# First tile's attention in an order of its own, two more PSUM banks, spread weight sums; experts through ScalarE's Silu

**Profiler page.** The page is one execution under the profiler, slowest core; times in us unless marked ns, Lnnn a source line. Parts: engine busy times, 40 slices in busy tenths (PEclk is TensorE's granted clock), DMA queues, the critical chain, the costliest instruction groups (busy, mean ns, idle before and its releaser), DMA issues.

```text
span 2971.1 us, 60285 instructions
## 1 busy us (share of the span) xinstructions
PE 2851.0 (96%) x23679; PEld 2313.4 (78%) x23723; DVE 1973.6 (66%) x5695; ACT 1818.5 (61%) x4740; POOL 564.6 (19%) x619
## 2 busy tenths in 40 slices
PE   7899999999999999999999999999999999998883
PEld 6778888888888888888888888888888888865462
DVE  3455766776666676767666676667666677667595
ACT  4466666666676666666676666666667666654141
POOL 0011111111011111111111111111111111111274
PEclk9999999999999999999999999999999999999997
DMA  7301211111101111111101111111100111003188
GB/s 252 98 21 67 71 45 44 41 39 36 36 8 40 39 39 38 38 38 38 33 10 33 37 37 37 37 38 38 33 19 23 37 37 37 21 21 104 40 145 231
DMA packets 127963, 154.15 MB, mean 52 GB/s; under 512 B 16041, under 2 KB 117735, under 8 KB 126880
## 3 DMA queue, kind: packets, MB, share of 16 engines
q1 hardware_dynamic: 111168, 133.53, 14.2%
q0 software_dynamic: 15360, 12.57, 2.8%
q10 hardware_dynamic: 1152, 4.19, 0.3%
HBM read 129.31 MB, written 49.91 MB: 60 GB/s over the span
## 4 chain that ended last, share of the span: by engine, by line
PE 89%; DVE 3%; POOL 2%; DMA 2%; issue 2%; ACT 1%; SPq 0%; POOLq 0%; DVEq 0%
PE psS L687 25%; PE psW L687 19%; PE psC L687 12%; PE psB L687 10%; PE psD L687 9%; PE psW L778 5%; PE psD L959 4%; PE psC L839 1%; PE psB L839 1%; PE psB L710 1%; POOL out_x L1372 1%; PE psC L710 1%; DMA out_x<-wv,wq 1%; POOL out_odd L1372 1%; POOL expert_in L1347 1%
## 5 line engine op out<-in xcount | busy, mean ns | idle before, releaser
L687 PE MATMUL psW<-prTA,cx 128*128 128x256 f32 x2048 | 491.5, 383 | 0.7 <-ACT prTA L1080 0.7
L687 PE MATMUL psS<-cxT,qk 128*128 128x256 f32 x2016 | 485.0, 384 | 0.0
L687 PEld LDWEIGHTS psW<-prTA,cx 128*128 128x128 f32 x2048 | 377.4, 190 | 62.8 <-issue 16.6
L687 PEld LDWEIGHTS psS<-cxT,qk 128*128 128x128 f32 x2016 | 364.2, 191 | 45.0 <-issue 0.5
L1458 DVE TENSOR_REDUCE smA<-psS 128x2 f32<-128x512 f32 x252 | 174.3, 692 | 301.8 <-PE psS L687 298.9
L1305 POOL TENSOR_TENSOR stB<-stB,neg_half 128x1 f32<-128x1 f32 x128 | 70.7, 553 | 1594.1 <-DVE stB L1433 1293.8
L1106 ACT ACTIVATE prA<-psS,smA 128x256 f32<-128x256 f32 x504 | 234.3, 470 | 187.9 <-DVE smA L1458 178.4
L1209 ACT ACTIVATE prD<-prD,smD 128x256 f32<-128x256 f32 x504 | 249.6, 498 | 26.2 <-DVE smD L1652 26.2
L1113 ACT ACTIVATE prA<-prA,smA 128x256 f32<-128x256 f32 x512 | 231.0, 502 | 12.2 <-DVE smA L1469 9.3
L1652 DVE CUSTOM_DVE_ANT_0 prD<-psD,mask_add 128x256 f32<-128x256 f32 x504 | 185.2, 419 | 62.3 <-issue 62.3
L1080 ACT ACTIVATE prTA<-psW 128x512 f32<-128x512 f32 x258 | 153.3, 594 | 96.1 <-PE psW L778 88.3
(11 more groups left out here) (328 smaller groups left out, 6056.8 us busy)
## 6 DMA issues: line engine op xcount, KB each, us to landing
cx<-in_ctx SPq DMA_DIRECT2D x32, 512.0 KB
cxT<-in_ctxT SPq DMA_DIRECT2D x64, 256.0 KB
cxD<-in_ctx SPq DMA_DIRECT2D x32, 512.0 KB, 4.1
cxTD<-in_ctxT SPq DMA_DIRECT2D x64, 256.0 KB, 4.7
expert_in<-in_c_empty_rows SPq DMA_DIRECT2D x32, 289.0 KB, 8.5
mask<-in_mask SPq DMA_DIRECT2D x64, 128.0 KB, 2.7
wq<-expert_in SPq DMA_DIRECT2D x17, 289.0 KB, 3.2
out_odd<-in_c_zero_rows SPq DMA_DIRECT2D x17, 256.0 KB
```

The source lines that it names most:

```text
L687: return pe.matmul(out, lhsT, rhs, start=first, stop=last, **kw)
```

**Starting point.**

| what | value |
|---|---|
| time, median of 3 | 2968.77 us (2968.74 to 2969.77) |
| the profiled execution's own time | 2973.2 us |
| its span | 2971.1 us |
| PE busy | 2851.0 us (96%) |
| DVE busy | 1973.6 us (66%) |
| ACT busy | 1818.5 us (61%) |
| POOL busy | 564.6 us (19%) |
| share of the chain that ended last | PE 89%, DVE 3%, POOL 2%, DMA 2% |

**Reference program.**

```python
x = x + _L0_xattn_ref(_layernorm(x), ctx_1024, Wq, Wk, Wv, Wo)   # 16 heads of 64
x = x + _L0_attn_ref(...)
x = x + _L0_ffn_ref(...)      # weight_quant: scale = 1 / mean(abs(w)), clip(round(w * scale), -1, 1) / scale
x = x + _L1_xattn_ref(...)    # masked, 16 heads of 16
x = x + _L1_attn_ref(...)
x = x + _L1_ffn_ref(...)      # 32 experts, top 4

# _L0_xattn_ref
sim = jnp.einsum('bihd,bjhd->bhij', q, k) * SCALE
attn = jax.nn.softmax(sim, axis=-1)
out = jnp.einsum('bhij,bjhd->bihd', attn, v).reshape(B, N, INNER) @ Wo

# _L1_ffn_ref, per expert on its buffered rows xe
h = jax.nn.silu(jnp.einsum('ecd,edi->eci', xe, W1)) * jnp.einsum('ecd,edi->eci', xe, W3)
ye = jnp.einsum('eci,eid->ecd', h, W2)
```

**Modification.** Tile 0's attention gets lists of its own for TensorE, ScalarE and VectorE, run ahead of the interleaved ones. In tile 0 the product a_z goes to the two banks of psC by turns instead of psW, so that a_tr waits for the copy of the last transpose and not for that of the last product. The weight sums are one per unit in units 0 to 3 (before: two in each of units 0 and 1), and quantising stands after the softmax's reciprocal instead of ahead of it. TensorE gets 24 more filler matmuls at the start (64 to 88) and 24 new ones ahead of the first transpose. In the experts ScalarE's Silu replaces Exp and three VectorE operations.

```diff
+TENSOR_OPENING = listed("""
+    0:a_xt 0:a_q 0:a_qp.0.0 0:a_qp.1.0 0:a_qp.0.1 0:a_qp.1.1 0:a_s.0 0:a_s.1 0:a_tr.0 0:a_s.2 0:a_z.0 0:a_tr.1
+    0:a_s.3 0:a_z.1 0:a_tr.2 0:a_s.4 0:a_z.2 0:a_tr.3 0:a_s.5 0:a_z.3 0:a_tr.4 0:a_s.6 0:a_z.4 0:a_tr.5 0:a_s.7
+    0:a_z.5 0:a_tr.6 0:a_v.0 0:a_tr.7 0:a_z.6 0:a_z.7 0:a_v.1 0:a_y
+""")
+SCALAR_OPENING = listed("""
+    0:a_xt 0:a_q 0:a_qp.0.0 0:a_qp.1.0 0:a_qp.0.1 0:a_qp.1.1 0:a_s.0 0:a_n.0 0:a_s.1 0:a_tr.0 0:a_n.1 0:a_s.2
+    0:a_tr.1 0:a_n.2 0:a_z.0 0:a_s.3 0:a_tr.2 0:a_n.3 0:a_z.1 0:a_s.4 0:a_tr.3 0:a_n.4 0:a_z.2 0:a_s.5 0:a_tr.4
+    0:a_n.5 0:a_z.3 0:a_s.6 0:a_tr.5 0:a_n.6 0:a_z.4 0:a_s.7 0:a_tr.6 0:a_n.7 0:a_z.5 0:a_tr.7 0:a_z.6 0:a_v.0
+    0:a_z.7 0:a_v.1
+""")
+VECTOR_OPENING = listed("""
+    0:a_ln 0:a_nx 0:a_q 0:a_qp.0.0 0:a_qp.1.0 0:a_qp.0.1 0:a_qp.1.1 0:a_s.0 0:a_n.0 0:a_s.1 0:a_n.1 0:a_s.2
+    0:a_n.2 0:a_s.3 0:a_n.3 0:a_s.4 0:a_n.4 0:a_s.5 0:a_n.5 0:a_s.6 0:a_n.6 0:a_s.7 0:a_n.7
+""")
...
+        def mixed_bank(t, u):
+            return psC[:, u % 2, :] if t.c == 0 else psW[:]
...
-                    if tile.exists and tile.c < TILES:
+                    if tile.exists and tile.c < TILES and (tile.c or (0, name, args) not in opening):
                         stages[name](tile, *args)
...
+            for _, name, args in opening:
+                stages[name](Tile(0), *args)
             for c in range(-1, TILES):
...
             pe.wait_ge(s_setup_pool, 7)
-            for _ in range(64):
+            for _ in range(88):
                 mm(psB[:, 0, 0:P], onesb[:], onesb[:], True, True)
...
             def a_s(t, u):
...
-                if t.c == 0 and u == 3:
+                if t.c == 0 and u == 4:
                     weight_means()
             def a_tr(t, u):
+                if t.c == 0 and u == 0:
+                    for _ in range(24):
+                        mm(psD[:, 1, 0:P], onesb[:], onesb[:], True, True)
                 pe.wait_ge(probs.sem, probs.at(t, u))
                 if u == 0:
                     pe.wait_ge(mapped_odd.sem, mapped_odd.at(t, 2))
-                if u:
+                elif t.c == 0:
+                    pe.wait_ge(probsT.sem, probsT.at(t, u - 1))
+                else:
                     pe.wait_ge(mixed.sem, mixed.at(t, u - 1))
...
             def a_z(t, u):
                 b = u % 2
                 pe.wait_ge(probsT.sem, probsT.at(t, u))
+                if t.c == 0 and u == 0:
+                    pe.wait_ge(mapped_even.sem, mapped_even.at(t, 3))
+                    pe.wait_ge(mapped_odd.sem, mapped_odd.at(t, 3))
+                if t.c == 0 and u >= 2:
+                    pe.wait_ge(mixed.sem, mixed.at(t, u - 2))
...
-                        ins = mm(psW[:, c * 2 * P:(c + 1) * 2 * P], cx[:, t.par, b * KC + kc, c * P:(c + 1) * P],
+                        ins = mm(mixed_bank(t, u)[:, c * 2 * P:(c + 1) * 2 * P], cx[:, t.par, b * KC + kc, c * P:(c + 1) * P],
                                  prTA[:, u % 2, kc, :], kc == 0, kc == KC - 1)
...
-                act.activation(ex_h[:, p, 0, :], psSW[p][:, 0:CAP], ACT.Exp, scale=-1.0).then_inc(ex_exp.sem, 1)
+                act.activation(ex_h[:, p, 0, :], psSW[p][:, 0:CAP], ACT.Silu).then_inc(ex_silu.sem, 1)
...
-            def sum_weights(half):
+            def sum_weights(n):
+                half, k = n // 2, n % 2
                 dve.wait_ge(s_raw, 16 * len(raw_loads))
-                for k, w in enumerate((up_raw, down_raw)):
-                    dve.tensor_reduce(wsum[:, half, k:k + 1], w[half], AX.X, ALU.add,
-                                      apply_absolute_value=True).then_inc(s_setup_dve, 1)
+                dve.tensor_reduce(wsum[:, half, k:k + 1], (up_raw, down_raw)[k][half], AX.X, ALU.add,
+                                  apply_absolute_value=True).then_inc(s_setup_dve, 1)
...
-                if t.c == 0 and u < 2:
+                if t.c == 0 and u < 4:
                     sum_weights(u)
-                if t.c == 0 and u == 3:
+                if t.c == 0 and u == 4:
                     weight_scales()
-                if t.c == 0 and u >= 4:
-                    quantise_weights(u - 4)
 
             def a_n(t, u):
                 dve.wait_ge(exp_done.sem, exp_done.at(t, u))
                 dve.reciprocal(smA[:, u % 2, 2, :], smA[:, u % 2, 1, :]).then_inc(inv_sum.sem, 1)
+                if t.c == 0 and u >= 4:
+                    quantise_weights(u - 4)
...
             def expert_up(e):
                 p = e.par
-                dve.wait_ge(ex_exp.sem, ex_exp.at(e, 0))
+                dve.wait_ge(ex_silu.sem, ex_silu.at(e, 0))
                 h = ex_h[:, p]
-                dve.tensor_scalar(h[:, 0, :], h[:, 0, :], 1.0, None, ALU.add).then_inc(ex_act.sem, 1)
-                dve.wait_ge(ex_act.sem, ex_act.at(e, "plus1"))
-                dve.reciprocal(h[:, 0, :], h[:, 0, :]).then_inc(ex_act.sem, 1)
-                dve.wait_ge(ex_act.sem, ex_act.at(e, "inverse"))
-                dve.tensor_tensor(h[:, 0, :], psSW[p][:, 0:CAP], h[:, 0, :], ALU.mult).then_inc(ex_act.sem, 1)
-                dve.wait_ge(ex_act.sem, ex_act.at(e, "silu"))
                 dve.tensor_tensor(h[:, 1, :], psSW[p][:, CAP:2 * CAP], h[:, 0, :], ALU.mult).then_inc(ex_act.sem, 1)
```

More of the change, by code:

```diff
@@ L535, in build @@
         ex_xT_ps, ex_xT_in = Signal(sem("ex_xT_ps"), 1), Signal(sem("ex_xT_in"), 1)
-        ex_up_ps, ex_exp = Signal(sem("ex_up_ps"), 1), Signal(sem("ex_exp"), 1)
-        ex_act = Chain(sem("ex_act"), ["plus1", "inverse", "silu", "h"])
+        ex_up_ps, ex_silu = Signal(sem("ex_up_ps"), 1), Signal(sem("ex_silu"), 1)
+        ex_act = Chain(sem("ex_act"), ["h"])
         ex_down_ps, ex_rows = Signal(sem("ex_down_ps"), 1), Signal(sem("ex_rows"), 1)
@@ L549, in added, with run @@
             return 16 * KC * (E // ADDERS + 1 if e.c == E - 1 else e.c // ADDERS + 1)
-        def run(eng, order, finish, stages, extra=None, late=None):
+        def run(eng, opening, order, finish, stages, extra=None, late=None):
             def body(t):
@@ L656, in traffic @@
                         sp.dma_start(out_odd[bass.ts(n, CAP), :], a["c_zero_rows"]).then_inc(s_tables, 16)
-            run(sp, [], [], {}, traffic)
+            run(sp, [], [], [], {}, traffic)
             for p in range(2):
@@ L1045, in warm @@
                     mm(bank, identb[:], up_w[:, 0, 0:512], True, True)
-            run(pe, TENSOR_ORDER, TENSOR_FINISH, {k: v for k, v in locals().items() if k in STAGE_NAMES}, late=late)
+            run(pe, TENSOR_OPENING, TENSOR_ORDER, TENSOR_FINISH, {k: v for k, v in locals().items() if k in STAGE_NAMES}, late=late)
             def expert_turn(e):
@@ L1125, in a_z @@
                 copy(qk[:, :, b, 4 * quarter:4 * quarter + 4, :],
-                     psW[:].rearrange("p (c h s) -> p c h s", c=DC, h=4)).then_inc(mixed.sem, 1)
+                     mixed_bank(t, u).rearrange("p (c h s) -> p c h s", c=DC, h=4)).then_inc(mixed.sem, 1)
             def a_v(t, half):
@@ L1254, in m_gu @@
                 act.activation(gl[:, 0, :], psC[:, 1, 0:E], ACT.Exp, scale=-1.0).then_inc(route.sem, 1)
-            run(act, SCALAR_ORDER, SCALAR_FINISH, {k: v for k, v in locals().items() if k in STAGE_NAMES}, late=late)
+            run(act, SCALAR_OPENING, SCALAR_ORDER, SCALAR_FINISH, {k: v for k, v in locals().items() if k in STAGE_NAMES}, late=late)
             def expert_turn(e):
@@ L1350, in m_put @@
                     ).then_inc(scattered[t.par], 16)
-            run(pool, GPSIMD_ORDER, GPSIMD_FINISH, {k: v for k, v in locals().items() if k in STAGE_NAMES})
+            run(pool, [], GPSIMD_ORDER, GPSIMD_FINISH, {k: v for k, v in locals().items() if k in STAGE_NAMES})
             for p in range(2):
@@ L1786, in m_put @@
                 dve.tensor_tensor(put[:, p, :], rt[:, 7, :], rt[:, 3, :], ALU.add).then_inc(route.sem, 1)
-            run(dve, VECTOR_ORDER, VECTOR_FINISH, {k: v for k, v in locals().items() if k in STAGE_NAMES}, late=late)
+            run(dve, VECTOR_OPENING, VECTOR_ORDER, VECTOR_FINISH, {k: v for k, v in locals().items() if k in STAGE_NAMES}, late=late)
             def expert_weights(e):
```

**After the run.** The kernel now needs 0.54% less time.

| what | before | changed |
|---|---|---|
| time, median of 4 | 2969.27 us (2968.74 to 2973.06) | 2952.81 us (2951.67 to 2955.35) |
| span of the profiled execution | 2971.1 us | 2953.4 us |
| DVE busy | 1973.6 us | 1896.3 us |
| unit 1's scores start on TensorE, tile 0 | 24.23 us | 23.23 us |
| attention of tile 0 added to x ("the mark") | 79.78 us | 63.21 us |

The ratio is 0.9946, 95% interval 0.9934 to 0.9957: 16.5 us less. The mark comes 16.57 us earlier, and the span is 17.7 us shorter, so that nearly all of it lies in the first 80 us. What follows scatters by some us with the execution: from the mark to the first expert rows it took 2732.5 us before and 2734.7 changed (2730.1 to 2734.7 in the eleven profiles of this document), and from there to the last addition 129.9 and 127.2 us (125.2 to 129.9).

A forecast was written before the change was run, and what follows sets the result against it. The first tile, run alone, and the experts, paced by GpSimd, were taken to set the end, with TensorE binding the tiles between. Savings of 13.4 us and 1.5 us, 15 us together, gave 2968.8 - 15 = 2954 us, range 2949 to 2960.

The forecast's parts named there:

- the first tile: Tile 0, which runs alone before all other tiles: shorter idle gaps, fewer waits and no copy in the loop save 13.4 us.
- The loop of units: First tile, remaining units: own banks take the copy out; 4.87 us per unit against 4.1 us of TensorE work, 5 us saved.
- The weight sums and the clock after them: First tile after unit 0's scores: first transposes after 4.3 us, not 8.0, save 3.7 us; work at kept clock saves 2.3 us.
- The fillers: First tile: 24 further fillers shorten the idle gap before the queries, 2.4 us; fillers keep the clock for next scores, 2.3 us.
- The experts: Expert stage: GpSimd's 3.7 us per expert bounds it, so nearly all of VectorE's relief is off the path; 1.5 us in all.
- a shorter fill: Experts: the fill is 2.5 us shorter, less 1.3 us for a table load; with a few late rows earlier, 1.5 us.
- The way to a slower kernel: Experts: Silu and Copy share no table, two 1.28 us loads make ScalarE 4.3 us per expert; 2974 us; chance of slower 0.03.
- 1.3 us for the load: Experts' fill: one ScalarE table load costs 1.3 us, taken off the 2.5 us that the fill gains.

**Why the prediction was right, and where its steps missed.**

The forecast was 2954 us; the change brought 2969.27 us down to 2952.81 us, ratio 0.9946 (0.9934 to 0.9957). The main cause is the first tile's attention, which runs alone and on which all other tiles wait. From the start of TensorE's scores of unit 1 to VectorE's addition of the attention's output (below: the stretch) it took 55.55 us before and takes 39.98 us now in the two profiles, 15.57 us less, against 16.5 us by the medians of the whole kernel. The forecast put 13.4 us into the first tile and 1.5 us into the experts, so place and total were right. Its terms were not all, and that they add up to the total is in part luck: the loop brought 6.7 us instead of 5, the sums and the clock behind them 4.9 instead of 6.0, the fillers and the experts next to nothing that can be told in the time, and the order of tile 0 some 3.9 us that were not in the sum.

- **The loop of units.** The forecast said that two banks of their own take ScalarE's copy of the product out of the loop and bring a unit from 4.87 to some 4.1 us, 5 us in all. The mechanism is right. A unit now takes 3.89 us, and the chain of waits holds nothing but TensorE from 21.5 to 56.8 us. Going back to one bank, all else equal (tile 0 in the interleaved lists, its wait for constants moved away), made the stretch 49.43 instead of 42.76 us, 6.67 us more. The term was too small because transposes that start without waiting take 0.44 us, not the 0.63 us of the row, and because waits were allowed for that don't occur.

- **The weight sums and the clock after them.** The forecast said 3.7 us for the earlier first transposes and 2.3 us for work no longer done at half clock, which it put down to the fillers. Measured in the changed profile, the first transposes end 3.6 us after unit 0's scores instead of 8.0, and the next scores take 1.73 instead of 3.41 us. With the sums and quantising put back and the two banks kept, the stretch was 47.64 us instead of the same 42.76, 4.88 us more. Ahead of the first transposes TensorE then idled 3.83 us, in spite of 24 fillers just before, and the granted clock went from 1.00 to 0.50, its levels of 2.4 and 1.2 GHz. The Trainium skill, page "TensorE: Matmul & The Clock Gate", section "Part 1: The HAM clock gate (the "warmup" mystery)", gives the clock these two levels and lets it fall after idling; the trace agrees, with 0.50 after the 3.83 us.

- **The fillers: this step missed.** The forecast gave them the clock behind the wait ahead of the first transposes (of the softmax's weights), and 2.4 us at the start. With 64 fillers at the start and none ahead of those transposes the kernel took 2952.17 us in one execution, and the stretch was 39.98 us, the same. With a wait of only 1.24 us the clock stayed up without fillers; and where the wait was 3.83 us, 24 fillers did not hold it. So what keeps the clock there is the spread of the sums. At the start the rows fit the mechanism, a shorter idle gap, but only in half of the executions. From the first transposes of x to unit 1's scores TensorE took 14.09, 14.06 and 13.02 us in the three profiles with 64 fillers, 13.02 us in four of the eight with 88 and 11.40 us in the other four. The 11.40 us came where TensorE had idled 0.70 to 1.28 us ahead of the transposes of x, with the granted clock at 1.00 throughout; in the other seven it had idled 1.73 to 3.07 us, and the clock fell to 0.50. The means differ by 1.5 us (13.7 and 12.2). That is a reading of single executions and was not timed. The changed kernel's own profile has 13.02 us, as one with 64 fillers has, so its 1.0 us less than before at the start can't be put down to the fillers.

- **A wait that the forecast did not see.** The lists of tile 0 also move six matmuls on setup weights, which wait for the last of all constants to be loaded, from the middle of its attention to behind it. The kernel before reached them at 46.46 us, when the load had landed at about 42.2 us (issued at 40.0, landed 2.2 us later). A faster loop reaches them at 38.3 us, and the load is there at 42.86 us. With everything of the change but the lists the kernel took 2963.22 us and TensorE idled 4.56 us there; with that wait and its six matmuls moved behind the attention it took 2954.88 us, and the stretch fell from 51.55 to 42.76 us. Of these 8.79 us 4.56 are idling, 2.50 the six matmuls and 1.7 the slow product and transposes behind them, as the granted clock was down to 0.50. So without this side of the lists more than half of the first tile's gain would have been lost. The forecast came out right since the change had it, not because it was reckoned with.

- **The rest of the lists** is 2.78 us (42.76 to 39.98). The first reciprocal no longer stands behind the second maximum, which is 1.67 us (first transposes 3.14 us after the start of unit 1's scores instead of 4.81). The rest is at the end: TensorE no longer waits 0.79 us for the copy of unit 6's transposes, since the first half of the product with Wv stands there now, and from the start of those transposes to the start of that product's second half it takes 7.27 instead of 8.38 us. Banks 6.67, sums 4.88 and this 2.78 are 14.3 of the 15.57 us. Another 1.09 us are the six matmuls, which stand in the chain of the kernel before with that length and now run behind the attention; no run moved them alone, and the sum takes it that the parts add up. Some 0.5 us is given back there: the second tile's first transposes start 16.1 us earlier (80.35 to 64.26), the addition 16.57.

- **The experts.** The forecast said that VectorE's relief is off the path and gave 1.5 us for a shorter fill. Silu alone gave a ratio of 0.9996 (0.9987 to 1.0005): no gain that can be measured. GpSimd's additions, from the first to the last, took 129.9 us before, 127.2 with the change, 127.4 with Silu alone and 127.1 with the first tile alone and no Silu, so the difference of the two profiles is not Silu's. The fill (the work ahead of GpSimd's first addition) gains at most 1.34 us instead of the forecast's 2.5, since the first expert's down product stands behind the second expert's up product in TensorE's order. In the kernel before, TensorE waited for VectorE there:

```profile
2806.74 1.89 PE L687 MATMUL psW<-qk,cxT 128*128 128x256 f32 x8
2809.97 1.13 PE L687 MATMUL psC<-cxT,qk 128*128 128x256 f32 x4 [1.34 <-DVE qk L1811]
```

and in the changed one it doesn't, but its first up product ran partly at the lower level (granted clock 0.68 on average from 2790 to 2795 us) and took 3.26 us instead of 1.99:

```profile
2790.47 3.26 PE L711 MATMUL psS<-qk,cxT 128*128 128x256 f32 x8
...
2794.00 1.89 PE L711 MATMUL psW<-qk,cxT 128*128 128x256 f32 x8
2795.73 1.03 PE L711 MATMUL psC<-cxT,qk 128*128 128x256 f32 x4
```

- **The way to a slower kernel**, two table loads per expert, did not happen. The whole trace has one additional load, and it runs while ScalarE would wait for TensorE anyway:

```profile
2791.33 1.28 ACT L1301 ACT_TABLE_LOAD   x1
2793.76 0.38 ACT L1301 ACTIVATE qk<-psS 128x256 f32<-128x256 f32 x1 [1.15 <-PE psS L711]
```

The Trainium skill, page "ScalarE: Activation LUTs", section "Table sets: the hidden batching unit", says that copy is in every set. By that, Copy and Silu need no switching; the single load agrees. The forecast's 1.3 us for the load was not on the path.

**Left open:** the first tile's part without Silu measured 13.0 us less (9.8 to 17.8), the whole change 16.5 us (12.8 to 19.6) against other executions of the kernel before. The intervals overlap, and whether Silu adds something beside the faster first tile can't be told.

**What to carry to other kernels.**

In a stretch that runs alone, compare the loop's period with one engine's own work: the difference is what ordering and buffers can give, and the row that ends each wait names the buffer. Before trusting that sum, look for one-time waits placed in the middle of the stretch, above all for loads: one that costs nothing at today's pace can eat half of the gain once the loop is faster (here 8.79 of 15.57 us). Relief of an engine that is as busy as the limiting one can be worth nothing while the limiting one keeps its pace: in the experts VectorE was busy 99.1 of 130 us and GpSimd 92.7, and with VectorE down to 30.5 us the ratio was 0.9996.

**What the hardware showed that was not expected.**

- The clock at the start differs between executions, and the rows show where it begins. With 88 fillers, which always started at 1.48 us, the queries ran at 1.00 throughout in four profiles and partly at 0.50 in four. The fillers took between 6.53 and 7.93 us, as their pace rose from some 12 per us to 22 at a point between 4 and 8 us that differed, and the idle gap between them and the first transposes of x was 0.70 to 2.20 us. The clock fell in the four profiles with a gap of 1.73 to 2.20 us and not in the four with 0.70 to 1.28 us, and where it fell TensorE took 1.62 us longer to unit 1's scores (13.02 instead of 11.40). Slower fillers thus went with a faster start. The Trainium skill, page "TensorE: Matmul & The Clock Gate", section "Part 1: The HAM clock gate (the "warmup" mystery)", says that the point where the clock changes varies between runs of one kernel; these rows agree.
- From unit 1's scores on tile 0 repeats to 0.03 us: 55.55 and 55.52 us in the two profiles with the old first tile, 39.98 us in three with the new one. A single profile tells such a stretch apart better than medians of whole runs that scatter by some us.
- A wait of 4.56 us inside a pipelined loop cost 7.7 us: behind it the granted clock was 0.50, and three groups of matmuls took 3.15 us longer than at full clock (2.50, 3.41 and 0.60 us instead of 1.09, 1.83 and 0.44).
